# Where a two-block transformer tower takes the quantisation steps of its last layer's weights: fewer in the value, output and last projections, more in the feed-forward

## The chip, the cores and the metric

The kernel runs on all 8 cores of one Trainium2 chip. Each core takes 2 of the 16 sequences and the whole set of weights, and no core talks to another. The time is that of the slowest core in device microseconds, from the start of the program to its end.

A core has five engines with queues of their own: PE (TensorE, matrix products and transpositions), DVE (VectorE), ACT (ScalarE), POOL (GpSimd) and SP (SyncE, which here only issues transfers). Each queue runs in the order in which it is written, and the queues wait for each other by semaphores. PE's results go to eight PSUM banks. DVE and ACT read them from there.

## The reference

A state-space kernel makes 128 tokens for each sequence, a class token is put before them, and the tower of two blocks follows. Cut to what matters:

```
h = s4d(x)                                      # 16 sequences x 128 tokens x 1024
h = concat(cls_tok, h)
h = h + attention(layernorm(h))                 # 32 heads, causal; Wq, Wk, Wv, Wo
h = h + low_rank_ffn(layernorm(h))              # 1024 -> U1 -> 256 -> V1 -> 2 x 2752,
                                                # silu(gate) * up, -> U2 -> 256 -> V2 -> 1024
h = h + layernorm(h) @ weight.T + bias          # the "last projection", 1024 x 1024
h = h + mx_ffn(layernorm(h))                    # w_gate, w_up: 2752 x 1024; w_down: 1024 x 2752

mx_linear(x, w) = mx_qdq(x) @ mx_qdq(w).T
mx_qdq(x): for each group of 32 numbers, a shared power of two from the group's largest,
           each number divided by it, rounded to 4 exponent and 3 mantissa bits,
           clipped, and multiplied back
```

The weights of `mx_ffn` are known before anything else is computed, so their `mx_qdq` can be done at any time ahead of the last layer. That is what the change moves about.

## The kernel before

Activations stand transposed: `hT[:, k]` holds 128 features by T = 257 columns (two times 128 tokens and the class column), k = 0 to 7. A projection of 1024 by 1024 is 8 units; a unit is 8 products of 128x128 weights with 128x257 activations (in the trace 16 matmuls, since the products are of 32-bit floats), which go to one PSUM bank. The order of the program is: state-space part; `v` (value projection, 8 units); `att` (16 rounds: 8 tiles of heads by 2 sequences, with the query and key units between them); `tail` (2 rounds); `wo` (output projection with the first residual, 8 units); a layer norm; `u1` (the two rank-256 products, kept in `pT`); `ffn` (22 blocks f of 128 features: gate and up units, then `down`, the products with U2); `v2` (second residual); a layer norm; `wl` (last projection, third residual); a layer norm; `mx` (the quantised layer).

**The steps.** The 67 pieces of the quantised layer's weights are 43 of gate and up (128 rows by 1024) and 24 of down (8 row blocks by pieces of 1024, 1024 and 704 columns). Each piece goes through a chain over all five queues, and a "step" p is one turn of that chain, in which DVE works on three pieces at once:

```
SP    load piece p+2 into one of 4 buffers       once DVE has clipped piece p-2
DVE   L301 group maximum of piece p              128x1024, waits for the load
DVE   L297 clip piece p-2 to fp8                 waits for POOL's scaling of p-2
DVE   L812, L283 scales (128x32)
POOL  L288, L292 scales (128x32), L717 scale piece p      128x1024
ACT   L1261 widen piece p-2 to bf16              waits for DVE's clip
DVE   L823 multiply piece p-3 by its scales      waits for ACT's widening
PE    L1532 transpose the piece (8 matmuls), ACT L1242/L1245 copy it out of its one PSUM bank
```

Pieces whose last DVE part falls in `att` are transposed by a DMA instead of PE and ACT. `turns(...)` are PE's transpositions with ACT's copies (`keep`). `TURNS` is worked out from the same table: a piece is turned two points after its step at the earliest, at most one to a point (2 in `v`, 3 in `v2`, none in `att`, `tail` and `wl`, all that are left at `end`).

**What sets the order.** `piece_points` (L118) is a table written by hand: for each point of the program it says how many steps are taken there, 70 in all (67 pieces and a lag of 3). Every queue reads it: `steps(...)` on DVE and POOL, `widen(...)` on ACT, `turns(...)` on PE and ACT, and the loop over `POINTS` on SP, in which the loads of the other weights (`load_chunk`, five slots) stand behind the pieces' loads of the same point.

Around the change:

- `v`: ACT takes the unit out of PSUM (L1361), lays out the rows (`value_rows`), copies a turned piece, then widens one. PE's next transposition waits for ACT's copy, since they share one bank.
- `wo`: DVE does the step, then the residual (L1058). POOL adds up the blocks and their squares for the layer norm (`add_block`, L732 and L737), then does its part of the step. After the last unit POOL subtracts the mean from half of the blocks (`centre`, L743).
- `u1`: DVE does a step, then multiplies the product by the reciprocal deviation (L1122), and again. PE's first gate unit waits for both products.
- `ffn`: for each f DVE multiplies silu(gate) with up (L1130), then does a step. ACT makes the silu (L1448), copies the turned piece, widens.
- `wl`: DVE does the step, then the residual (L1055, L1058). POOL as in `wo`.

Of the kernel before, what the change touches and what calls it, by code (L numbers as in the profile page):

```python
# [26 lines left out]
KD = D // P  # L27
# [6 lines left out]
KR = RK // P  # L34
NF = (FF + P - 1) // P
# [82 lines left out]
def piece_points():  # L118
    at, n = {}, 0

    def put(point, count):
        nonlocal n
        at[point] = (n, min(n + count, PIECES + ROUND_LAG))
        n = min(n + count, PIECES + ROUND_LAG)

    for c in range(8):
        put(("s4d", c), 0)
    for m in range(KD):
        put(("v", m), 2 if m == 3 else 1)
    for g in range(GROUPS):  # L130
        put(("att", g), 1)
    for i in range(2):
        put(("tail", i), 1)
    for m in range(KD):
        put(("wo", m), 1)
    for m in range(KR):
        put(("u1", m), 1)
    for f in range(NF):
        put(("ffn", f), 0 if f == NF // 2 else 1)
    put(("v2",), 1)  # L140
    for m in range(KD):
        put(("wl", m), 1 if m < 6 else 0)
    put(("end",), 0)
    for f in range(7):
        put(("mx", f), 1 if f < LATE_STEPS else 0)
    assert n == PIECES + ROUND_LAG
    return at
# [5 lines left out]

PVB, QB, SQS_BANK = 6, 7, 5
POINTS = piece_points()


# [4 lines left out]
def by_dma(p):  # L162

    return POINTS["att", 0][0] <= p + ROUND_LAG < POINTS["att", GROUPS - 1][1]
# [145 lines left out]
def tower(nc, io, out_d, mem):  # L310
# [181 lines left out]
    for f in range(NF):  # L492
        units += [("mgate", f, "act"), ("mup", f, "dve")]
    units += [("down", m, "dve") for m in range(KD)]
    U = {(kind, m): n for n, (kind, m, _) in enumerate(units)}

    def unit_bank(kind, m):
        ring = ATT_UNIT if kind in "vqk" else UNIT
        return ps[:, ring[U[kind, m] % len(ring)]]
# [32 lines left out]
    def turned(p):  # L532

        if not by_dma(p):
            order = [q for point in POINTS for q in TURNS[point]]
            return sem["q_turned"], order.index(p) + 1
        return dma_turned[p % DQ], 16 * sum(1 for q in range(p % DQ, p + 1, DQ) if by_dma(q))
# [251 lines left out]
    def _(v):  # L789
# [327 lines left out]

        with_norm("wo", BO, 1)
        for m in range(KR):
            steps("u1", m)  # L1120
            v.wait_ge(sem["unit_ready"], U["u1", m] + 1)
            v.tensor_tensor(pT[:, m], unit_bank("u1", m)[:, 0:T], r, ALU.mult).then_inc(sem["unit_dve"], 1)  # L1122
        v.wait_ge(*turned(max(q for q in range(2, PIECES, DQ) if by_dma(q))))
        for f in range(NF):
            n = block_rows(f)
# [858 lines left out]
```

## Time and profile before

| | |
|---|---|
| median of 3 runs | 556.51 us (553.7 to 568.99) |
| profiled execution, its own time | 555.13 us |
| its span on the slowest core (core 6) | 553.4 us |
| spans of the other cores | 546.8 to 551.4 us |
| PE busy | 429.0 us (78%) |
| DVE busy | 402.0 us (73%) |
| POOL busy | 266.7 us (48%) |
| ACT busy | 244.9 us (44%) |
| chain that ended last, by engine | PE 35%, DVE 22%, DVE's queue 14%, issue 14%, ACT 7% |

In the trace the stages of core 6 lie so: `v` from 85 to 128 us, `att` and `tail` to 239, `wo` to 270, layer norm and `u1` to 288, `ffn` to 376, `v2` and its layer norm to 394, `wl` to 432, its layer norm and the quantisation of its result to 457, `mx` to the end. No engine is busy throughout. Which one sets the pace differs from stage to stage, so a stage is read by itself: the queue that has no gap, or the wait in which the pacing queue stands.

### The profile page before, as it was taken

How to read it: one execution, taken by the hardware profiler on the slowest of the kernel's cores; microseconds unless marked ns; L12 is line 12 of the kernel's file. 1: busy time of each engine (PE TensorE's matmuls, PEld its weight loads, DVE VectorE, ACT ScalarE, POOL GpSimd, SP SyncE). 2: the span in 40 equal slices, each digit the busy share in tenths (PEclk: the TensorE clock that was granted, in tenths of full speed). 3: DMA queues.
4: the chain of work that ended last, by engine and by line, in shares of the span. 5: the costliest groups of instructions: out<-in, count | busy, mean ns of one | idle time of the engine just before them, and what ended most of it. 6: DMA issues, size and time to landing. Idle time of an engine off the chain costs nothing.

```text
span 553.4 us, 10542 instructions; the slowest of 8 cores (546.8 to 553.4 us)
## 1 busy us (share of the span) xinstructions
PE 429.0 (78%) x3054; PEld 356.0 (64%) x3054; DVE 402.0 (73%) x840; ACT 244.9 (44%) x471; POOL 266.7 (48%) x344
## 2 busy tenths in 40 slices
PE   0047859969999999789659789986894467898877
PEld 0036747858899898768447567765784346787745
DVE  4989578984677767878877787876699475777731
ACT  3735331557556555655426556553233063522200
POOL 3649902664664565559834555567268303100000
PEclk9986897979999999999989999998898777999969
DMA  5600001589899879868526576676061001000001
GB/s 144 222 0 1 4 1 39 155 263 206 205 224 225 208 214 215 201 182 265 183 76 168 178 253 217 234 232 224 35 220 35 1 4 62 2 2 2 1 31 47
DMA packets 37687, 71.64 MB, mean 129 GB/s; under 512 B 19968, under 2 KB 21248, under 8 KB 37632
## 3 DMA queue, kind: packets, MB, share of 16 engines
q1 hardware_dynamic: 37632, 70.98, 44.8%
q8 instruction: 26, 0.43, 0.4%
q14 instruction: 29, 0.24, 0.1%
HBM read 65.72 MB, written 1.05 MB: 121 GB/s over the span
## 4 chain that ended last, share of the span: by engine, by line
PE 35%; DVE 22%; DVEq 14%; issue 14%; ACT 7%; DMA 4%; POOL 4%; SPq 0%; ACTq 0%; POOLq 0%
PE ps L1552 16%; DVEq L814 8%; PE ps L1874 4%; DVE quant L297 4%; DMA quant<-wgu 3%; PE ps L1693 3%; PE ps L1669 2%; DVE quant L301 2%; POOL quant L717 1%; ACT work L1448 1%; PE ps L1617 1%; POOL ln_t L737 1%; PE ps L1680 1%; PE ps L1618 1%; PE ps L1532 1%
## 5 line engine op out<-in xcount | busy, mean ns | idle before, releaser
L717 POOL TENSOR_TENSOR quant<-quant 128x1024 f32<-128x1024 f32 (+1 forms) x67 | 123.9, 1849 | 10.0 <-POOL quant L292 0.2
L1552 PE MATMUL ps<-yT_t,ring 128*128 128x257 f32 x416 | 94.0, 381 | 1.5 <-POOL yT_t L743 1.5
L1261 ACT ACTIVATE mx_weights<-quant 128x1024 bf16<-128x1024 fp8e4 (+2 forms) x59 | 52.5, 902 | 76.7 <-DVE quant L297 76.7
L1552 PEld LDWEIGHTS ps<-yT_t,ring 128*128 128x128 f32 x416 | 77.8, 191 | 12.4 <-issue 1.9
L301 DVE TENSOR_REDUCE quant<-quant 128x32 f32<-128x1024 f32 (+1 forms) x67 | 78.5, 1172 | 6.6 <-DMA quant<-wgu 5.9
L288 POOL TENSOR_SCALAR quant<-quant 128x32 int32<-128x32 int32 (+1 forms) x67 | 22.5, 336 | 110.9 <-DVE quant L283 109.8
L297 DVE TENSOR_SCALAR quant<-quant 128x1024 fp8e4<-128x1024 f32 (+3 forms) x81 | 64.9, 802 | 4.2 <-POOL quant L717 2.6
L1552 PE MATMUL ps<-pz,ring 128*128 128x257 f32 (+1 forms) x208 | 52.7, 401 | 8.3 <-DVE pz L1122 5.6
L1552 PE MATMUL ps<-mx_weights,ring 128*128 128x257 f32 x224 | 56.5, 409 | 1.0 <-DVE mx_weights L1021 1.0
L1552 PEld LDWEIGHTS ps<-pz,ring 128*128 128x128 f32 (+1 forms) x208 | 40.9, 199 | 16.0 <-issue 9.3
L1552 PEld LDWEIGHTS ps<-mx_weights,ring 128*128 128x128 f32 x224 | 45.0, 206 | 8.5 <-issue 1.6
L1532 PE MATMUL ps<-identb_t,mx_weights 128*128 128x128 bf16 (+1 forms) x392 | 32.7, 226 | 23.0 <-ACT mx_weights L1242 14.6
L1552 PE MATMUL ps<-pz,mx_weights 128*128 128x257 bf16 (+1 forms) x352 | 44.9, 284 | 5.1 <-DVE yT_t L1196 3.7
L1532 PEld LDWEIGHTS ps<-identb_t,mx_weights 128*128 128x128 bf16 (+1 forms) x392 | 25.9, 101 | 35.3 <-issue 32.5
L1552 PEld LDWEIGHTS ps<-pz,mx_weights 128*128 128x128 bf16 (+1 forms) x352 | 34.9, 102 | 12.0 <-issue 6.2
L783 POOL COPY acls_t<-yT_t 128x1 f32<-128x1 f32 (+1 forms) x22 | 5.2, 235 | 69.5 <-DVE yT_t L1196 69.1
L1578 PE MATMUL ps<-ident_t,mx_weights 128*128 128x128 f32 x48 | 10.0, 379 | 36.9 <-DVE mx_weights L899 26.8
L823 DVE TENSOR_TENSOR mx_weights<-mx_weights,ps 128x1024 bf16<-128x1024 bf16 (+2 forms) x59 | 34.2, 590 | 2.5 <-ACT mx_weights L1261 2.1
L1578 PEld LDWEIGHTS ps<-ident_t,mx_weights 128*128 128x128 f32 x48 | 8.2, 202 | 38.3 <-issue 38.3
L1245 ACT ACTIVATE mx_weights<-ps 128x1024 bf16<-128x1024 bf16 (+1 forms) x24 | 21.7, 913 | 22.9 <-PE ps L1532 22.7
L576 POOL TENSOR_TENSOR mx_weights<-mx_weights 128x2048 f32<-128x2048 f32 x8 | 30.8, 3881 | 0.0
L1242 ACT ACTIVATE mx_weights<-ps 128x1024 bf16<-128x1024 bf16 x27 | 27.4, 1015 | 4.6 <-PE ps L1532 4.6
(263 smaller groups left out, 832.6 us busy)
## 6 DMA issues: line engine op xcount, KB each, us to landing
quant<-wgu SPq DMA_DIRECT2D x43, 512.0 KB, 5.0
quant<-wd SPq DMA_DIRECT2D x16, 512.0 KB, 4.6
ring<-v SPq DMA_DIRECT2D x12, 512.0 KB, 6.4
ring<-wv SPq DMA_DIRECT2D x8, 512.0 KB, 11.9
ring<-wq SPq DMA_DIRECT2D x8, 512.0 KB, 5.5
ring<-wk SPq DMA_DIRECT2D x8, 512.0 KB, 5.6
ring<-wo SPq DMA_DIRECT2D x8, 512.0 KB, 5.9
ring<-wl SPq DMA_DIRECT2D x8, 512.0 KB, 5.3
```

The costliest lines, as they stand in the source:

```text
L288: return v.tensor_scalar(scale.bitcast(I32), amax.bitcast(I32), float(EXP_TINY), float(-(7 << 23)), ALU.max, ALU.add)
L297: return v.tensor_scalar(q8, x, 240.0, -240.0, ALU.min, ALU.max, saturate=False)
L301: return v.tensor_reduce(amax, x, AX.X, ALU.max, apply_absolute_value=True)
L576: return engine.tensor_tensor(slots_[c % len(slots_)].rearrange("p h (k m) -> p h k m", k=8), p1[:, :, :, None].to_broadcast((P, HC, 8, 16 ...
L717: pool.tensor_tensor(x, x, per_group(inverse), ALU.mult).then_inc(sem["q_scaled"], 1)
L814: v.drain()
L823: last = v.tensor_tensor(out, out, g[:, :, :, None, :].to_broadcast((P, k, width // MG, MG // 2, 2)), ALU.mult)
L1242: last = a.activation(wgu[:, m], bank, ACT.Copy)
L1261: last = a.activation(out, q8[:, mid % 2, at:at + k * width].rearrange("p (k m) -> p k m", k=k), ACT.Copy)
L1532: last = pe.transpose(bank[0:n, k], source, identb[:])
L1552: last = pe.matmul(unit_bank(kind, m)[0:rows_, 0:T], lhs(k), rhs(k), start=k == ks[0], stop=k == ks[-1])
L1874: last = pe.matmul(unit_bank("down", m)[:, 0:T], wd[0:n, f, P * m:P * m + P], aqT[0:n, f, 0:T], start=f == 0, stop=f == NF - 1)
```

## The change

It has two parts. The table takes one step less at `v` (unit 3 had two), one less at `wo` (none at the last unit), two less at `wl` (none at units 4 and 5), and four more at `ffn` (blocks 4, 11 and 18 have two each; 11 had none). `att`, `tail`, `u1`, `v2` and `mx` keep their counts, but other pieces fall on them: from unit 4 of `v` to `wo` a point has a piece one number lower than before, from `u1` to block 3 of `ffn` two lower, from block 5 to 10 one lower, from block 12 one higher and from block 19 to `wl` two higher. Of the transpositions, `v` has one less (three), and `v2` one more (three). And on DVE alone, the two steps of `u1` stand behind both multiplications instead of one before each.

```
@@ piece_points
     for m in range(KD):
-        put(("v", m), 2 if m == 3 else 1)
+        put(("v", m), 1)
...
     for m in range(KD):
-        put(("wo", m), 1)
+        put(("wo", m), 1 if m < KD - 1 else 0)
...
     for f in range(NF):
-        put(("ffn", f), 0 if f == NF // 2 else 1)
+        put(("ffn", f), 2 if f in (4, 11, 18) else 1)
     put(("v2",), 1)
     for m in range(KD):
-        put(("wl", m), 1 if m < 6 else 0)
+        put(("wl", m), 1 if m < 4 else 0)
@@ block.vector
         for m in range(KR):
-            steps("u1", m)
             v.wait_ge(sem["unit_ready"], U["u1", m] + 1)
             v.tensor_tensor(pT[:, m], unit_bank("u1", m)[:, 0:T], r, ALU.mult).then_inc(sem["unit_dve"], 1)
+        for m in range(KR):
+            steps("u1", m)
```

Since one line is added at 1122 and one taken away at 1120, everything from 1122 on stands one line lower in the changed file (L1552 is L1553 there), and the multiplications L1122 are L1121.

On PE in the value projection, from unit 5 to unit 7 (L1552 the unit's products, L1639 and L1640 the transpositions of the values, L1532 those of pieces), there stood before:

```order
L1552 MATMUL ps<-mx_weights,ring 128x257 x8
L1639 MATMUL ps<-ident_t,mx_weights 128x128 x2
L1640 MATMUL ps<-ident_t,mx_weights 128x128
L1532 MATMUL ps<-identb_t,mx_weights 128x128 x16
L1552 MATMUL ps<-mx_weights,ring 128x257 x8
L1639 MATMUL ps<-ident_t,mx_weights 128x128 x2
L1640 MATMUL ps<-ident_t,mx_weights 128x128
L1532 MATMUL ps<-identb_t,mx_weights 128x128 x8
```

and now:

```order
L1553 MATMUL ps<-mx_weights,ring 128x257 x8
L1640 MATMUL ps<-ident_t,mx_weights 128x128 x2
L1641 MATMUL ps<-ident_t,mx_weights 128x128
L1533 MATMUL ps<-identb_t,mx_weights 128x128 x8
L1553 MATMUL ps<-mx_weights,ring 128x257 x8
L1640 MATMUL ps<-ident_t,mx_weights 128x128 x2
L1641 MATMUL ps<-ident_t,mx_weights 128x128
L1533 MATMUL ps<-identb_t,mx_weights 128x128 x8
```

The two pieces that were turned one behind the other after unit 5 are now turned after units 5 and 6.

On DVE from the end of the second layer norm (L1046) to the first block of the feed-forward (L1130, now L1131), before:

```order
L1046 SCALAR_TENSOR_TENSOR ln_t<-ln_t 128x257
L301 TENSOR_REDUCE quant<-quant 128x32
L297 TENSOR_SCALAR quant<-quant 128x1024
L812 TENSOR_SCALAR ps<-quant 128x32
L283 TENSOR_SCALAR quant<-quant 128x32
L823 TENSOR_TENSOR mx_weights<-mx_weights,ps 128x1024
L1122 TENSOR_TENSOR pz<-ps,ln_t 128x257
L301 TENSOR_REDUCE quant<-quant 128x32
L297 TENSOR_SCALAR quant<-quant 128x1024
L812 TENSOR_SCALAR ps<-quant 128x32
L283 TENSOR_SCALAR quant<-quant 128x32
L823 TENSOR_TENSOR mx_weights<-mx_weights,ps 128x1024
```

and now:

```order
L1046 SCALAR_TENSOR_TENSOR ln_t<-ln_t 128x257
L1121 TENSOR_TENSOR pz<-ps,ln_t 128x257 x2
L301 TENSOR_REDUCE quant<-quant 128x32
L297 TENSOR_SCALAR quant<-quant 128x1024
L812 TENSOR_SCALAR ps<-quant 128x32
L283 TENSOR_SCALAR quant<-quant 128x32
L823 TENSOR_TENSOR mx_weights<-mx_weights,ps 128x1024
L301 TENSOR_REDUCE quant<-quant 128x32
L297 TENSOR_SCALAR quant<-quant 128x1024
L812 TENSOR_SCALAR ps<-quant 128x32
L283 TENSOR_SCALAR quant<-quant 128x32
L823 TENSOR_TENSOR mx_weights<-mx_weights,ps 128x1024
```

Both multiplications now stand ahead of both steps; ACT's and PE's order around them is unchanged.

On DVE from block 4 of the feed-forward to block 5, now (before, the five rows from L301 to L823 stood there once):

```order
L1131 SCALAR_TENSOR_TENSOR work<-ps,b_t,work 128x257
L301 TENSOR_REDUCE quant<-quant 128x32
L297 TENSOR_SCALAR quant<-quant 128x1024
L812 TENSOR_SCALAR ps<-quant 128x32
L283 TENSOR_SCALAR quant<-quant 128x32
L823 TENSOR_TENSOR mx_weights<-mx_weights,ps 128x1024
L301 TENSOR_REDUCE quant<-quant 128x32
L297 TENSOR_SCALAR quant<-quant 128x1024
L812 TENSOR_SCALAR ps<-quant 128x32
L283 TENSOR_SCALAR quant<-quant 128x32
L823 TENSOR_TENSOR mx_weights<-mx_weights,ps 128x1024
L1131 SCALAR_TENSOR_TENSOR work<-ps,b_t,work 128x257
```

Two steps follow each other with nothing between them.

## Rows read from the trace of the kernel before

**Rows 1.** Stretches: length; PE, PEld, DVE, ACT, POOL busy; PEclk, DMA share, GB/s.

```profile
106.00:111.00 5.00, 5.00 (x26) 4.05 (x24) 4.72 (x7) 2.08 (x6) 3.48 (x5) 1.00 0.49 139
...
116.00:121.00 5.00, 4.39 (x17) 3.68 (x18) 4.39 (x9) 2.44 (x3) 2.66 (x4) 0.50 0.94 290
...
124.00:239.00 115.00, 110.11 (x687) 98.30 (x686) 82.29 (x210) 66.54 (x150) 62.75 (x73) 1.00 0.85 207
```

**Rows 2.** Timeline of PE, value projection: start us, us, line, operation, [idle before].

```profile
107.40 3.64 PE L1552 MATMUL ps<-mx_weights,ring 128*128 128x257 f32 x16
...
116.61 1.01 PE L1532 MATMUL ps<-identb_t,mx_weights 128*128 128x128 bf16 x8 [3.66 <-ACT mx_weights L1242]
117.42 5.79 PE L1552 MATMUL ps<-mx_weights,ring 128*128 128x257 f32 x16
```

**Rows 3.** Timeline of DVE, value projection, two steps one behind the other.

```profile
109.69 1.22 DVE L301 TENSOR_REDUCE quant<-quant 128x32 f32<-128x1024 f32 x1
110.82 1.81 DVE L297 TENSOR_SCALAR quant<-quant 128x1024 fp8e4<-128x1024 f32 x1
...
113.52 1.21 DVE L301 TENSOR_REDUCE quant<-quant 128x32 f32<-128x1024 f32 x1
```

**Rows 4.** Timeline of POOL, end of the output projection.

```profile
271.53 0.32 POOL L288 TENSOR_SCALAR quant<-quant 128x32 int32<-128x32 int32 x1
...
274.24 2.23 POOL L743 TENSOR_TENSOR yT_t<-hT_t,ln_t 128x1028 f32<-128x1028 f32 x1
```

**Rows 5.** Timeline of DVE, second layer norm and rank-256 products.

```profile
274.51 2.12 DVE L1033 TENSOR_SCALAR ln_t<-ln_t 128x257 int32<-128x257 int32 x1
276.70 0.29 DVE L1035 TENSOR_SCALAR ln_t<-ln_t 128x257 int32<-128x257 int32 x1
...
280.89 1.22 DVE L301 TENSOR_REDUCE quant<-quant 128x32 f32<-128x1024 f32 x1 [0.16 <-issue]
...
287.42 0.42 DVE L1122 TENSOR_TENSOR pz<-ps,ln_t 128x257 f32<-128x257 f32 x1
```

**Rows 6.** Timeline of PE, rank-256 products and first gate unit.

```profile
276.62 1.98 PE L1552 MATMUL ps<-yT_t,ring 128*128 128x257 f32 x8 [1.49 <-POOL yT_t L743]
...
278.88 3.70 PE L1552 MATMUL ps<-yT_t,ring 128*128 128x257 f32 x16
288.20 3.77 PE L1552 MATMUL ps<-pz,ring 128*128 128x257 f32 x8 [5.62 <-DVE pz L1122]
```

**Rows 7.** Timeline of ACT, from the last widening of `u1` to the first silu.

```profile
286.62 1.06 ACT L1261 ACTIVATE mx_weights<-quant 128x1024 bf16<-128x1024 fp8e4 x1 [1.85 <-DVE quant L297]
290.33 1.28 ACT L1448 ACT_TABLE_LOAD   x1 [2.65 <-PE ps L1552]
```

**Rows 8.** Timeline of DVE, feed-forward: blocks 2 and 3, then 11 to 13.

```profile
299.89 0.49 DVE L1130 SCALAR_TENSOR_TENSOR work<-ps,b_t,work 128x257 f32<-128x257 f32 x1 [0.64 <-ACT work L1448]
...
301.42 0.68 DVE L297 TENSOR_SCALAR quant<-quant 128x1024 fp8e4<-128x1024 f32 x1
...
303.72 0.49 DVE L1130 SCALAR_TENSOR_TENSOR work<-ps,b_t,work 128x257 f32<-128x257 f32 x1 [0.65 <-ACT work L1448]
...
336.65 0.48 DVE L1130 SCALAR_TENSOR_TENSOR work<-ps,b_t,work 128x257 f32<-128x257 f32 x1 [0.55 <-ACT work L1448]
...
341.50 0.48 DVE L1130 SCALAR_TENSOR_TENSOR work<-ps,b_t,work 128x257 f32<-128x257 f32 x1 [0.82 <-ACT work L1448]
```

**Rows 9.** Timeline of PE, last projection and the sums after it.

```profile
393.93 28.06 PE L1552 MATMUL ps<-yT_t,ring 128*128 128x257 f32 x128
431.76 1.20 PE L1563 MATMUL ps<-ln_t,ones_t 128*128 128x257 f32 x2 [9.77 <-POOL ln_t L732]
```

**Rows 10.** Timeline of POOL, last projection: blocks 3 and 6 of the sums.

```profile
416.98 0.64 POOL L732 TENSOR_TENSOR ln_t<-ln_t,hT_t 128x257 f32<-128x257 f32 x1 [0.48 <-DVE hT_t L1058]
...
430.88 0.73 POOL L732 TENSOR_TENSOR ln_t<-ln_t,hT_t 128x257 f32<-128x257 f32 x1
431.57 0.64 POOL L737 TENSOR_TENSOR ln_t<-ln_t,work 128x257 f32<-128x257 f32 x1
```

More of the change, by code:

```diff
@@ L128, in piece_points @@
     for m in range(KD):
-        put(("v", m), 2 if m == 3 else 1)
+        put(("v", m), 1)
     for g in range(GROUPS):
@@ L134, in piece_points @@
     for m in range(KD):
-        put(("wo", m), 1)
+        put(("wo", m), 1 if m < KD - 1 else 0)
     for m in range(KR):
@@ L138, in piece_points @@
     for f in range(NF):
-        put(("ffn", f), 0 if f == NF // 2 else 1)
+        put(("ffn", f), 2 if f in (4, 11, 18) else 1)
     put(("v2",), 1)
     for m in range(KD):
-        put(("wl", m), 1 if m < 6 else 0)
+        put(("wl", m), 1 if m < 4 else 0)
     put(("end",), 0)
@@ L1119, in _ @@
         for m in range(KR):
-            steps("u1", m)
             v.wait_ge(sem["unit_ready"], U["u1", m] + 1)
             v.tensor_tensor(pT[:, m], unit_bank("u1", m)[:, 0:T], r, ALU.mult).then_inc(sem["unit_dve"], 1)
+        for m in range(KR):
+            steps("u1", m)
         v.wait_ge(*turned(max(q for q in range(2, PIECES, DQ) if by_dma(q))))
```

## The prediction

> **What bounds the kernel now.** I read the profile in this order: the times of the engines in each stage, to see that none is the bound throughout; the chain of waits, which changes hands between PE, DVE, ACT and POOL; and then the timelines of each stage that the change touches, to find which queue sets its pace. A step is worth nothing where its queue has slack, and its whole length where it has none.
>
> In the value projection PE should be continuous. A unit takes 3.64 us, but after unit 5 PE turns two pieces, and the second waits 3.66 us for ACT to copy the first out of the one bank [rows 2]. ACT is late because it stands in widenings that wait for DVE, one more of them than there are units. After the gap the next unit takes 5.79 us, not 3.64 [rows 2], and over 116 to 121 us the granted clock is 0.50, which is the 1.2 GHz level, against 1.00 before the gap and in all of attention [rows 1]. From there to 239 us PE is busy 110 of 115 us [rows 1], so attention goes at PE's pace and whatever is won or lost before it is carried through.
>
> In the output projection, POOL is the late one: its last step runs from 271.53 to 274.24, and only then does it begin the centring, 2.23 us long [rows 4]. PE's first rank-256 product waits 1.49 us for that [rows 6]. DVE's shift L1033 in the norm takes 2.12 us, the same kind and size right behind it 0.29 [rows 5]. L1033 began at 274.51, just after the centring, and ended with it at 276.6 [rows 4, 5].
>
> Between the norm and the feed-forward DVE does two steps from 280.89, with the multiplications between and behind them; the second is at 287.42 [rows 5], though its product had been ready at 282.6 [rows 6]. PE waits 5.62 us and then runs its first 8 matmuls in 3.77 us, against 1.98 for the same number above [rows 6].
>
> In the feed-forward the period of a block is 303.72 - 299.89 = 3.83 us [rows 8]: DVE's multiplication and maximum, its clip, ACT's widening, ACT's silu, DVE again. DVE waits for the silu at each block, 0.64 and 0.65 us. Blocks 11, which has no step, and 12 together take 4.85 us [rows 8].
>
> In the last projection PE does its 128 matmuls in 28.06 us to 422.0 and then waits 9.77 us for POOL's sums [rows 9]. POOL and DVE with six steps are the bound: from block 3 of the sums to block 6 POOL takes 430.88 - 416.98 = 13.90 us [rows 10], 4.63 each.
>
> **Value projection: one step less.** Now each unit from 5 on has one transposition behind it, and ACT has no second widening ahead of it. PE went from the end of unit 5 (107.40 + 3.64 = 111.04) to the start of the next at 117.42, 6.38 us. The transpositions of the values and one piece remain, at most 1.0 us (the slow one in rows 2 alone took 1.01). That saves 5.4, and 5.79 - 3.64 = 2.15 for the clock: **-7.5 us**. The least it can be is the wait alone, -3.7; the most -7.5. I take the full value, since after the change nothing that ACT does between the two turns waits for DVE: DVE clips a piece in each 3.83 us [rows 3], PE's unit takes 3.64, and with its transpositions behind it some 4.4. DVE then has 7 us less in hand when attention begins, but also one step less to do. Cover: the loads. The query and key weights stand on SP's queue behind the pieces' loads, and move up with them.
>
> **Output projection and u1.** Without the last step, POOL centres at about 271.5 instead of 274.24: 2.7 earlier. The wait of 1.49 goes, L1033 finds the port free and saves 1.8, and the last residual comes earlier by up to half a microsecond. The norm then ends near 278.5. The second product ends at 282.6 less about 2.2 (the wait, and an earlier start), 280.4, and the multiplication behind it near 280.8. So PE may start its gate unit near 281, not 288.20. But that is not what counts, because of ACT: its queue has both widenings of `u1` ahead of the first silu, and these wait for DVE's clips. DVE begins its two steps at about 280.8, where it began them before, 280.89 [rows 5]. The last widening thus stays where it was, 286.62 with 1.06 us [rows 7]. What changes is the next: the table load of the silu no longer waits for PE till 290.33 but follows at 287.6: **-2.7 us**. The bounds are 0 (the load still late) and -6.6 (all by which the second multiplication comes earlier, 287.42 to 280.8).
>
> **Feed-forward: four steps more.** Each step in a double block begins when the one before it ends. Two such steps in the value projection are 113.52 - 109.69 = 3.83 us apart, with a clip of 1.81 us [rows 3] where the clip takes 0.68 in a single one [rows 8]: the second clip begins while POOL scales the piece of the first and waits for its end. ACT's silu of the next block stands behind both widenings, so the whole of it comes on top of the period. Blocks 4 and 18: 2 x 3.83 = 7.7. Block 11: before, the blocks 11 and 12 took 341.50 - 336.65 = 4.85 us [rows 8]; now 3 x 3.83 = 11.5; 6.6 more. Together **+14.3 us**. From below: with the clip at 0.68 a step costs 2.70 and the sum is 14.3 - 3 x 1.13 = 10.9; from above, see the slow rival, 22. I take 3.83, because the row is of the same two steps in the same order. PE has slack here.
>
> On the shared port the Trainium skill (SBUF — State Buffer, "Who interferes with whom") has a rule that speaks against doubling: DVE's second port pair is also POOL's, held as an exclusive lock for a whole instruction, and a DVE instruction in a two-port mode that comes second is blocked entirely. By that rule the trace agrees: 1.81 against 0.68 us. Without a lock the sum would be the 10.9 given above.
>
> **Last projection: two steps less.** After block 3 of the sums POOL has the step of unit 3, then nothing but sums: 4.63, and then two blocks of 0.73 + 0.64 = 1.37 [rows 10]. Block 6 begins at 416.98 + 4.63 + 2.74 = 424.35 instead of 430.88: -6.5. PE gets one transposition more after `v2` and so ends its units later than 422.0, but has until 425.1 for it. Its wait of 9.77 us shrinks to about one, so the sums that follow run in under the 1.20 us of rows 9 for a pair; that can give back up to 1.2 more over four pairs. **-7.0 us**, between -5.5 (PE later than thought) and -7.7.
>
> All else keeps its count. Sum: -7.5 - 2.7 + 14.3 - 7.0 = **-2.9 us**. On the profiled execution's own 555.13 us that gives 552.2. That execution lies 1.4 below the median of the three runs and 1.4 above the fastest, so I predict **552 us**, and let the range carry those 2 us.
>
> **The rivals.**
>
> 1. *Doubles slower, the kernel slower than before.* While DVE does two steps PE has nothing: its gap after a double is the usual half microsecond and 3.8 on top. After 3.66 us of waiting PE ran at half clock [rows 2], and after 5.62 us again [rows 6]. A block of the feed-forward is some 3.3 us of PE in a period of 3.83 (an estimate: 1.98 for its 8 matmuls [rows 6], half of 1.01 for a turn at full clock, half a block's matmuls for the products with U2). At half clock it is more than the period, and if PE's lead of about one block doesn't cover it, each of the three doubles loses up to 2.5 us more: +7.5, 559.7. It decides from 1 us in each double (2.9 / 3). Against: PE may begin 7 us earlier and ACT only 2.7, so PE comes in with a block in hand. The Trainium skill (TensorE: Matmul & The Clock Gate, "Why this matters for your kernels") likewise says that idle gaps between bursts of matmuls drop the array to its low clock; the trace agrees, as in rows 2. Chance 0.12.
>
> 2. *The loads hold the value projection's gain.* At 116 to 121 us the DMA engines are 0.94 busy at 290 GB/s [rows 1], and the change asks for the same bytes up to 7 us earlier. If attention begins when the weights are there and not when PE is, half of the 7.5 goes: 556. For: 0.85 busy all through attention [rows 1]. Against: from 106 to 111 us they are 0.49 busy at 139 GB/s [rows 1], and the first query weights are now issued there. Chance 0.13.
>
> 3. *Doubles cheap.* The second step fits partly into DVE's 0.65 us of waiting, or its clip doesn't meet POOL: 10.9 or less in place of 14.3, so 548.8. Chance 0.15.
>
> 4. *The move in `u1` does nothing* (what the change says doesn't come about), since ACT's widenings still stand ahead of the first silu and PE's early gate unit waits behind them: 2.7 less gain, 555. Chance 0.1.
>
> **How the numbers follow.** The forecast itself has 0.5. Its own terms reach from 549.5 to 555. With the rivals 2 to 4 the span is 548.8 to 556, and half of the first reaches 558; adding the scatter between runs, the range is **546 to 558**. A measurement of this kernel tells about 2% (11 us) from no change. Faster by over 2% needs below 545.4, which is the cheap doubles together with everything else at its best end: 0.05. Slower by over 2% needs above 567.6, the first rival twice over: 0.03. Same: 0.92.
>
> **What the changed kernel's profile would show.** Right: no wait of 3.7 us on PE between value units, attention from about 121 us instead of 128.4; POOL's centring of the second norm right behind the step of `wo` 6, L1033 near 0.3 us; both L1121 before 281 less the shift, and the table load right behind a widening; periods of about 7.7 us at blocks 4, 11 and 18 with clips near 1.8 us; PE's wait before the third sums about 1 us. Wrong: a gap on PE in attention for a load; periods well above 7.7 us, or blocks after a double that are longer than 3.83 with PE's clock at 0.5; a maximum L301 that waits for its load in a double.

## The result, and the profile after

The changed kernel takes **554.8 us** (median of 18 runs, 551.5 at best), the kernel before 556.5 in runs beside it: a ratio of **0.9953**, 95% interval 0.9935 to 0.997. By the ratio that is 2.6 us faster (1.7 to 3.6), by the medians 1.8, and either way well within 2%. The prediction was 552.0 us, with a range of 546 to 558.

In some executions of either kernel, the profiled one of the changed kernel among them, cores of one die or both show a lower granted clock (here 0.88 on cores 4 and 5, against 0.92 to 0.93) and run longer, so the ratio leaves such executions out, and the stage lengths after are the medians of cores 0 to 3, with the rows of core 0, while before all eight cores count.

An "act" below is DVE's multiplication of silu(gate) with up (L1130, L1131 after). The stages are cut at operations of DVE: the first of the first norm, the first softmax maximum, the first residual of the output projection, the first and the last act of the feed-forward, the norms ahead of and behind the last projection, the first act of the second feed-forward.

| us, median over cores | before | after | difference | predicted |
|---|---|---|---|---|
| first norm and value projection | 57.4 | 49.1 | -8.3 | -7.5 |
| attention | 99.1 | 103.1 (102.2 to 103.7) | **+4.0** | 0 |
| output projection, norm, u1 | 52.4 | 48.2 | -4.2 | -2.7 |
| feed-forward, first to last act | 78.2 | 92.7 | +14.5 | +14.3 |
| to the next norm | 18.0 | 17.6 | -0.4 | 0 |
| last projection | 43.4 | 36.0 | -7.4 | -7.0 |
| to the first act behind it | 26.9 | 26.4 | -0.5 | 0 |
| all of these | 375.5 | 373.5 | -2.0 | -2.9 |

(The medians are taken line by line, so they add up only roughly.)

**Value projection.** PE, the answer to [rows 2]: there is no wait any more, and the unit behind the transpositions is at full clock, 3.70 us instead of 5.79. The first query unit starts at 121.19, 36.8 us after the norm's first operation.

```profile
111.90 0.61 PE L1533 MATMUL ps<-identb_t,mx_weights 128*128 128x128 bf16 x8
112.34 3.70 PE L1553 MATMUL ps<-mx_weights,ring 128*128 128x257 f32 x16
...
121.19 3.70 PE L1553 MATMUL ps<-yT_t,ring 128*128 128x257 f32 x16
```

The stretches, columns as in [rows 1]: PE is busy almost without a break from 106 us to 214 (92.18 of the last 93 us), at a granted clock of 1.00. The loads do not hold PE: the DMA engines are 0.89 and 0.88 busy in the two stretches shown of the value projection, where [rows 1] have 0.49 and then 0.94. What is new stands at the end: from 214 on, the clock is 0.83 on this core.

```profile
106.00:111.00 5.00, 5.00 (x26) 4.37 (x25) 4.08 (x10) 3.81 (x8) 2.88 (x5) 1.00 0.89 299
...
116.00:121.00 5.00, 5.00 (x38) 4.48 (x37) 4.92 (x6) 3.98 (x9) 3.43 (x4) 1.00 0.88 286
121.00:214.00 93.00, 92.18 (x575) 82.65 (x572) 68.37 (x168) 53.45 (x120) 54.31 (x63) 1.00 0.91 226
214.00:224.00 10.00, 8.07 (x47) 7.42 (x47) 8.30 (x23) 5.86 (x14) 5.00 (x7) 0.83 0.83 194
```

**Output projection and `u1`.** POOL centres at 267.58, right behind the step of unit 6:

```profile
265.70 1.91 POOL L717 TENSOR_TENSOR quant<-quant 128x1024 f32<-128x1024 f32 x1
267.58 2.19 POOL L743 TENSOR_TENSOR yT_t<-hT_t,ln_t 128x1028 f32<-128x1028 f32 x1
```

On DVE the shift L1033 takes 0.30 us, where [rows 5] have 2.12. The wait for POOL is not all gone: the operation ahead of the shift, L1030, now ends 0.15 us behind the centring and takes 1.05 us (0.30 to 0.81 before). DVE's two steps of `u1` follow at 276.75, behind both multiplications:

```profile
268.87 1.05 DVE L1030 TENSOR_SCALAR ln_t<-ln_t 128x257 f32<-128x257 f32 x1
269.99 0.30 DVE L1033 TENSOR_SCALAR ln_t<-ln_t 128x257 int32<-128x257 int32 x1
...
276.75 1.21 DVE L301 TENSOR_REDUCE quant<-quant 128x32 f32<-128x1024 f32 x1
```

On ACT the table load stands right behind the second widening, where in [rows 7] 2.65 us lay between them:

```profile
282.47 1.06 ACT L1262 ACTIVATE mx_weights<-quant 128x1024 bf16<-128x1024 fp8e4 x1 [1.85 <-DVE quant L297]
283.55 1.28 ACT L1449 ACT_TABLE_LOAD   x1
```

**Doubles** (blocks with two steps). DVE in blocks 4 and 5 of the feed-forward, the answer to [rows 8]. From act to act 309.11 - 301.39 = 7.72 us; the first clip takes 0.69, the second 1.80. The next block has 3.90. The doubles at 11 and 18 took 7.54 and 7.38, with second clips of 1.5 to 2.1 and 1.5 to 1.6 us by core.

```profile
301.39 0.48 DVE L1131 SCALAR_TENSOR_TENSOR work<-ps,b_t,work 128x257 f32<-128x257 f32 x1 [0.71 <-ACT work L1449]
...
302.92 0.69 DVE L297 TENSOR_SCALAR quant<-quant 128x1024 fp8e4<-128x1024 f32 x1
...
305.62 1.80 DVE L297 TENSOR_SCALAR quant<-quant 128x1024 fp8e4<-128x1024 f32 x1
...
309.11 0.48 DVE L1131 SCALAR_TENSOR_TENSOR work<-ps,b_t,work 128x257 f32<-128x257 f32 x1 [0.72 <-ACT work L1449]
...
313.01 0.48 DVE L1131 SCALAR_TENSOR_TENSOR work<-ps,b_t,work 128x257 f32<-128x257 f32 x1 [0.72 <-ACT work L1449]
```

PE waits 4.45 us there and starts again at a lower clock (four matmuls in 1.61 us instead of 1.09). That costs nothing, since the period behind it is the usual 3.90.

```profile
310.00 0.61 PE L1533 MATMUL ps<-identb_t,mx_weights 128*128 128x128 bf16 x8 [4.45 <-ACT mx_weights L1243]
310.44 1.61 PE L1769 MATMUL ps<-work,ring 128*128 128x257 f32 x4
```

One of the signs that the prediction named as "wrong" did appear: in the double at block 11 the maximum waits for its load, 0.2 to 0.6 us on five of the eight cores. It costs nothing there, since the clip behind it waits for the end of POOL's scaling in any case: the double takes 7.54 us on all eight. A wait of the same kind ahead of the doubles, at block 3, stands before and after (up to 1.81 us before, 0.20 to 1.53 after). Core 1, block 11:

```profile
333.08 0.89 DVE L301 TENSOR_REDUCE quant<-quant 128x22 f32<-128x704 f32 x1 [0.33 <-DMA quant<-wd]
333.88 1.71 DVE L297 TENSOR_SCALAR quant<-quant 128x1024 fp8e4<-128x1024 f32 x1
```

**Last projection.** PE waits 0.32 us for POOL, where [rows 9] have 9.77, and the first pair of sums takes 0.67 instead of 1.20.

```profile
400.07 29.51 PE L1553 MATMUL ps<-yT_t,ring 128*128 128x257 f32 x128
429.90 0.67 PE L1564 MATMUL ps<-ln_t,ones_t 128*128 128x257 f32 x2 [0.32 <-POOL ln_t L732]
```

**The end of attention**, which I had taken as unchanged. DVE in the last-but-one `head_out`, first before, then after (core 0 of each):

```profile
231.27 0.16 DVE L1088 TENSOR_TENSOR den_t<-ps,mx_weights 128x4 f32<-128x4 f32 x1
231.35 0.28 DVE L1089 TENSOR_TENSOR mx_weights<-mx_weights 128x128 f32<-128x128 f32 x1
...
231.80 0.27 DVE L1093 TENSOR_TENSOR mx_weights<-mx_weights,ps 128x128 f32<-128x128 f32 x1
```

```profile
228.06 0.16 DVE L1088 TENSOR_TENSOR den_t<-ps,mx_weights 128x4 f32<-128x4 f32 x1 [0.44 <-issue]
228.14 1.92 DVE L1089 TENSOR_TENSOR mx_weights<-mx_weights 128x128 f32<-128x128 f32 x1
```

POOL's scaling, before and after:

```profile
231.56 1.91 POOL L717 TENSOR_TENSOR quant<-quant 128x1024 f32<-128x1024 f32 x1
```

```profile
228.00 1.91 POOL L717 TENSOR_TENSOR quant<-quant 128x1024 f32<-128x1024 f32 x1
```

Before, L1089 begins 0.21 us ahead of the scaling and takes 0.28 us. After, DVE stands idle for 0.44 us that no semaphore explains ("issue"), begins 0.14 us behind it, and ends 0.15 us behind its end. This is so on all eight cores. PE then waits 2.68 us for this head, where it had waited 0.84, and comes back at half clock, four matmuls in 1.92 us:

```profile
230.65 1.05 PE L1694 MATMUL ps<-mx_weights 128*128 128x33 f32 x8 [2.68 <-DVE mx_weights L1093]
...
232.82 1.92 PE L1710 MATMUL ps<-mx_weights,ring 128*128 128x257 f32 x4
```

That L1089, with two inputs in SBUF (the memory on the chip in which the tiles stand), ends with POOL's operation agrees with the Trainium skill (SBUF — State Buffer, "Who interferes with whom"), by which a DVE instruction with two SBUF inputs contends with a POOL instruction that reads SBUF. L1093, with one input in PSUM, takes its 0.27 us also where it begins in the middle of the scaling, as at 231.80 above.

**Where the idle comes from.** A drain is an instruction of DVE's stream that computes nothing. Counting all of DVE's instructions in their order, waits and drains included, both kernels show such an idle at numbers 60 + 128k, wherever a drain stands just ahead of the number, and in the kernel before also at 956, between two operations of under 0.2 us. Before, core 0:

```profile
198.12 0.29 DVE L1098 TENSOR_TENSOR mx_weights<-mx_weights,ps 128x128 f32<-128x128 f32 x1 [0.53 <-issue]
...
270.81 0.42 DVE L1024 TENSOR_TENSOR ln_t<-ln_t,ps 128x257 f32<-128x257 f32 x1 [0.44 <-issue]
...
388.80 0.29 DVE L1030 TENSOR_SCALAR ln_t<-ln_t 128x257 f32<-128x257 f32 x1 [0.43 <-issue]
432.95 0.30 DVE L1035 TENSOR_SCALAR ln_t<-ln_t 128x257 int32<-128x257 int32 x1 [0.42 <-issue]
```

These are number 573 (572 is its wait, a drain ahead of that), 828, 1212 and 1340. Taking one step out of the value projection moves all that follows forward, and number 700 becomes L1088. The idle is some 0.35 us beyond the usual: L1098 has 0.16 elsewhere. In every kernel profiled here, and on all eight cores, each idle of DVE over 0.38 us that no semaphore explains stands at such a number or right behind it.

### The profile page after: what moved, and what is told of

Its sections match the earlier page's. It is cut to its first block, busy times and chain, and to the rows that moved or that the text cites. A ratio compares the mean times of both kernels' runs of the same rounds, so it can differ in the third digit from the quotient of the medians.

```text
span 567.0 us, 10542 instructions; the slowest of 8 cores (546.1 to 567.0 us)
## 1 busy us (share of the span) xinstructions
PE 455.9 (80%) x3054; PEld 377.9 (67%) x3054; DVE 402.5 (71%) x840; ACT 245.3 (43%) x471; POOL 265.7 (47%) x344
## 3 DMA queue, kind: packets, MB, share of 16 engines
HBM read 65.72 MB, written 1.05 MB: 118 GB/s over the span
## 4 chain that ended last, share of the span: by engine, by line
PE 41%; DVE 17%; DVEq 14%; issue 12%; ACT 6%; DMA 6%; POOL 4%; SPq 0%; ACTq 0%; POOLq 0%
PE ps L1553 23%; DVEq L814 8%; PE ps L1875 4%; DVE quant L297 4%; DMA quant<-wgu 3%; PE ps L1670 3%; PE ps L1694 2%; DMA quant<-wd 2%; DVE quant L301 1%; PE ps L1681 1%; ACT work L1449 1%; PE ps L1618 1%; POOL mx_weights L576 1%; DVEq L1143 1%; DVE quant L1160 1%
## 5 line engine op out<-in xcount | busy, mean ns | idle before, releaser
L1553 PE MATMUL ps<-yT_t,ring 128*128 128x257 f32 x416 | 105.0, 414 | 0.0
L1553 PEld LDWEIGHTS ps<-yT_t,ring 128*128 128x128 f32 x416 | 85.6, 210 | 13.4
L301 DVE TENSOR_REDUCE quant<-quant 128x32 f32<-128x1024 f32 (+1 forms) x67 | 78.6, 1173 | 3.0 <-DMA quant<-wgu 2.0
L297 DVE TENSOR_SCALAR quant<-quant 128x1024 fp8e4<-128x1024 f32 (+3 forms) x81 | 66.9, 827 | 3.2 <-POOL quant L717 1.6
L1533 PE MATMUL ps<-identb_t,mx_weights 128*128 128x128 bf16 (+1 forms) x392 | 36.1, 241 | 31.4 <-ACT mx_weights L1243 19.7
L1553 PE MATMUL ps<-mx_weights,ring 128*128 128x257 f32 x224 | 59.6, 426 | 1.3 <-DVE mx_weights L1021 1.3
L1533 PEld LDWEIGHTS ps<-identb_t,mx_weights 128*128 128x128 bf16 (+1 forms) x392 | 28.3, 108 | 44.9 <-issue 41.8
L1553 PE MATMUL ps<-pz,ring 128*128 128x257 f32 (+1 forms) x208 | 55.7, 418 | 3.1 <-ACT pz L1455 2.2
L1553 PEld LDWEIGHTS ps<-mx_weights,ring 128*128 128x128 f32 x224 | 47.0, 215 | 9.3 <-issue 1.7
L1553 PEld LDWEIGHTS ps<-pz,ring 128*128 128x128 f32 (+1 forms) x208 | 42.9, 208 | 12.4 <-issue 5.5
L1553 PE MATMUL ps<-pz,mx_weights 128*128 128x257 bf16 (+1 forms) x352 | 44.8, 283 | 4.3 <-DVE yT_t L1197 2.9
L1553 PEld LDWEIGHTS ps<-pz,mx_weights 128*128 128x128 bf16 (+1 forms) x352 | 34.9, 102 | 11.0 <-issue 5.3
L823 DVE TENSOR_TENSOR mx_weights<-mx_weights,ps 128x1024 bf16<-128x1024 bf16 (+2 forms) x59 | 34.2, 591 | 5.8 <-ACT mx_weights L1262 5.1
L1077 DVE TENSOR_REDUCE mx_t<-ps 128x4 f32<-128x516 f32 x16 | 11.1, 695 | 33.2 <-PE ps L1670 33.2
L1399 ACT ACTIVATE mx_weights<-ps,mx_t 128x129 f32<-128x129 f32 x64 | 18.3, 369 | 26.4 <-DVE mx_t L1079 26.4
```

Of the source, the lines that this page charges most:

```text
L297: return v.tensor_scalar(q8, x, 240.0, -240.0, ALU.min, ALU.max, saturate=False)
L301: return v.tensor_reduce(amax, x, AX.X, ALU.max, apply_absolute_value=True)
L823: last = v.tensor_tensor(out, out, g[:, :, :, None, :].to_broadcast((P, k, width // MG, MG // 2, 2)), ALU.mult)
L1533: last = pe.transpose(bank[0:n, k], source, identb[:])
L1553: last = pe.matmul(unit_bank(kind, m)[0:rows_, 0:T], lhs(k), rhs(k), start=k == ks[0], stop=k == ks[-1])
```

## The experiments

All but `before_shift6` start from the changed kernel with one drain more at DVE's start. Stage lengths are medians of the eight cores and, but for `before_shift6`, are compared with `shift1`. All ratios to the kernel before lie within 2% of 1.

**shift1** and **before_shift6**: is it the place in the stream?

```diff
+            v.drain()                 # before_shift6: six of them, in the kernel before
             v.wait_ge(sem["iotas"], 5)
```

> The changed kernel with one instruction more on DVE, a drain at the very start, where DVE waits for POOL anyway. Theory A (place in DVE's instruction stream): on every core, before and after, DVE shows an idle of some 0.35 us with no releaser at the instructions that stand 60 + 128k in its stream, wherever a drain stands just ahead (before: numbers 572, 828, 1212, 1340; after: 700, 1340, 1468). In the changed kernel number 700 is the first operation of the last-but-one head's output, which starts 0.35 us late; the next one, 0.28 us elsewhere, then comes just behind the start of POOL's scaling, takes 1.92 us, and PE waits 2.7 us and runs on at half clock. With one instruction more the idle falls on the drain, under a running operation: that operation is back at 0.28 us, from the first softmax maximum to the first residual 99.1 to 100.7 us instead of 102.2 to 103.7, and the kernel is 2 to 4 us faster than the changed one, a ratio to before of 0.988 to 0.992. Theory B (the attention meets its weight loads or PE's clock because it starts 8 us earlier): nothing changes, 102.2 to 103.7 us and a ratio of 0.995.

> The kernel before with six drains more at DVE's start. By theory A number 572 in its stream is now the first operation of the ninth head's output, behind a drain; it should start 0.35 us late, the next one should take 1.9 us instead of 0.28, and, if DVE has no slack in this part of attention, from the first maximum to the first residual 101.1 us instead of 99.1: 2 us slower, a ratio of 1.003 to 1.004; with slack 1.000. Theory B: no operation changes, ratio 1.000.

`shift1`: attention 99.4 to 99.5 us on seven cores and 100.5 on one; L1090, the same operation a line lower, is back at 0.28 us (core 0):

```profile
226.15 0.16 DVE L1089 TENSOR_TENSOR den_t<-ps,mx_weights 128x4 f32<-128x4 f32 x1
226.23 0.28 DVE L1090 TENSOR_TENSOR mx_weights<-mx_weights 128x128 f32<-128x128 f32 x1
```

`before_shift6`: the idle is at the ninth head, as foretold, and the product takes 1.93 us (core 0; the same on all eight):

```profile
199.77 0.16 DVE L1090 TENSOR_TENSOR den_t<-ps,mx_weights 128x4 f32<-128x4 f32 x1 [0.44 <-issue]
199.84 1.93 DVE L1091 TENSOR_TENSOR mx_weights<-mx_weights 128x128 f32<-128x128 f32 x1
```

Its attention takes 99.9 to 100.0 us on three cores and 102.6 to 102.7 on five, where 101.1 was expected. The slow product alone thus costs 0.8 us here; on the five, PE's clock falls more than 20 us later, behind a wait of 1.5 us that all eight cores have. Ratios to before: 0.9921 (0.9895 to 0.9947) for `shift1` and 1.0023 (1.0002 to 1.0045). So theory A holds for the place: one drain moves the loss out and six bring it into the old kernel.

What it is worth in all is less sure. In the profiled execution of `shift1` the 3.7 us are given back: the sum over the stages is 373.4 us against 373.5, with 0.8 more in the output projection, 0.8 in the feed-forward, 1.3 before the next norm and 0.6 in the last projection. The traces show what goes with each. Some 0.35 us of the first is the same idle, now at number 828 in the norm. In the feed-forward DVE waits for its load at block 3, 0.37 to 2.69 us by core (0.20 to 0.54 on cores 0 to 3 of the changed kernel). The last two go with PE's clock: the way to the next norm takes 17.7 us at a mean granted clock of 0.89 on core 5 and 19.2 at 0.74 on core 1, the last projection 36.0 us at 0.95 on core 1 and 37.8 at 0.87 on core 5. The changed kernel has such cores too (1, 6 and 7). By the times `shift1` is 1.8 us faster than the changed kernel, where 2 to 4 were expected, and the two intervals overlap.

**u1_back**: DVE's order in `u1` undone.

```diff
         for m in range(KR):
+            steps("u1", m)
             v.wait_ge(sem["unit_ready"], U["u1", m] + 1)
             v.tensor_tensor(pT[:, m], ...)
-        for m in range(KR):
-            steps("u1", m)
```

> As shift1, but with DVE's order in u1 as in the kernel before (step, multiplication, step, multiplication). The prediction's account: all of the gain between the last projection of attention and the feed-forward (from the first residual to the first act 52.4 us before, 48.2 after) comes from the table load that no longer waits for the second multiplication, so undoing the order costs 2.7 us or more, 50.9. The rival account: the step taken out of the output projection alone gives 3.6 (the norm 1.8 earlier, the shift in it 2.12 us to 0.30), the order some 0.5: 48.8 us.

From the first residual to the first act 49.8 us against 49.0: the order is worth 0.8, not 2.7. PE's wait does come back in full at the table load (core 2):

```profile
280.05 1.28 ACT L1449 ACT_TABLE_LOAD   x1 [2.65 <-PE ps L1553]
```

But the new order has a price that the prediction left out. With both multiplications ahead of them, the steps start 40.4 us behind the first residual in `shift1` and 38.5 here (core 0), and the second clip takes 1.81 us there and 1.47 here. Ratio to before 0.992 (0.9896 to 0.9944), the same as `shift1`.

**wo_back**: `put(("wo", m), 1)` again, and blocks 4 and 11 alone doubled.

> As shift1, with the step behind the last output block back on and block 18 of the feed-forward with one step instead of two. Account of the trace: the step holds POOL's centring for 2.7 us, the centring holds DVE's shift, and everything up to the first act follows: from the first residual to the first act 52.3 us instead of 49.05 (3.3 more), the feed-forward 3.5 less: no difference to shift1, so the step is worth as much as its double costs. The prediction's account, in which the widenings ahead of the first silu bound this stage: under 1 us more up to the first act, 3.5 us less in the feed-forward, 2.5 us faster than shift1.

To the first act 51.9 us, 2.9 more; the feed-forward 89.6, 3.9 less. POOL's centring and DVE's shift stand as in the kernel before (core 1):

```profile
267.18 2.24 POOL L743 TENSOR_TENSOR yT_t<-hT_t,ln_t 128x1028 f32<-128x1028 f32 x1
```

```profile
267.45 2.12 DVE L1034 TENSOR_SCALAR ln_t<-ln_t 128x257 int32<-128x257 int32 x1
```

So the step is what held this stage, as the trace's account had it, and the prediction's is refuted. That account's expectation of no gain was 1 to 1.6 us off: with the step left in, the stages take 371.8 us instead of 373.4, ratio 0.9895 (0.9847 to 0.9943, from two executions only).

**v_back**: `put(("v", m), 2 if m == 3 else 1)` again, and block 11 single.

> As shift1, with the second step of value unit 3 back and block 11 of the feed-forward with one step instead of two. The prediction's mechanism: PE's wait of 3.7 us between value units and the unit at half clock after it return, from the norm to the first softmax maximum 57.4 us instead of 49.5 (7.5 to 8.3 more), and the double at block 11 gives back 3.6: in all 4 to 4.6 us slower than shift1, a ratio to before near 1.000. Rival (the loads hold the value stage): less than 4 us come back and the sum is 0.

The value stage is back at 57.3 us (7.7 more) and the feed-forward 4.4 shorter. But attention takes 102.6 to 102.7 us on seven cores, which neither expectation had: the stages take 6.7 us more than in `shift1` instead of 4 to 4.6, and 3.2 of them are attention's. The ratio is 1.0039 (1.001 to 1.0068, from three executions). Here number 444 is the last product of a step, and the fourth head's product falls 0.15 us behind POOL's start at 167.71 (core 1):

```profile
167.00 0.69 DVE L823 TENSOR_TENSOR quant<-quant,ps 128x1024 bf16<-128x1024 bf16 x1 [0.29 <-issue]
167.78 0.16 DVE L1089 TENSOR_TENSOR den_t<-ps,mx_weights 128x4 f32<-128x4 f32 x1
167.86 1.91 DVE L1090 TENSOR_TENSOR mx_weights<-mx_weights 128x128 f32<-128x128 f32 x1
```

That costs 0.6 us on the core where nothing else happens (core 5, 100.0 us against 99.4). On the others PE's clock falls 50 us later, behind a wait of 1.5 us that all cores have. PE on core 1 and then on core 5, the same matmuls:

```profile
224.19 1.89 PE L1695 MATMUL ps<-mx_weights 128*128 128x33 f32 x8
225.89 4.33 PE L1711 MATMUL ps<-mx_weights,ring 128*128 128x257 f32 x10
```

```profile
223.28 1.05 PE L1695 MATMUL ps<-mx_weights 128*128 128x33 f32 x8 [0.48 <-DVE mx_weights L1094]
224.17 2.42 PE L1711 MATMUL ps<-mx_weights,ring 128*128 128x257 f32 x10
```

What decides whether a core drops there is open: in the kernel before none of eight did, in `shift1` one, in `before_shift6` five, here seven, in the changed kernel three of six (cores 4 and 5 left out), and no run was made for it.

**wl_back**: `1 if m < 6 else 0` for `wl`, and block 11 alone doubled.

> As shift1, with the steps of units 4 and 5 of the last projection back, and of the three doubles only that at block 11 left. By the prediction's terms: from the norm before the last projection to the one behind it 43.4 us instead of 36.0 to 37.8, from the first act to the last 85 to 86 instead of 93 (two doubles at 3.83 less), together within 1 us of shift1: the two steps gain what two doubles cost. If a double cost only its 2.7 us without the wait for POOL, this kernel would be 2 us slower than shift1.

Last projection 43.1 us, feed-forward 86.3, all stages 373.1 (shift1 373.4); ratio 0.9912 (0.988 to 0.9945). As expected: what two doubles cost (7.2 us), two steps there give, 6.5 against `shift1`, within the 1 us allowed.

**clip_first**: in the second step of a double the clip ahead of the maximum.

```diff
+                late = point[0] in ("ffn", "u1") and p > steps_at(*point)[0]
                 if p < PIECES:
-                    v.wait_ge(x_in[p % XS], ...); group_max(v, ..., amax)
+                    if not late: widest()        # the wait and the maximum, put into a function
                 ...                              # the clip of p - 2 and its scales
+                if p < PIECES and late: widest()
```

> As shift1, but in the second step of each double of the feed-forward and of u1 DVE does the clip ahead of the maximum. If a double costs 3.83 us because its second clip (1.8 us) meets POOL's scaling, the clip now starts ahead of the scaling, takes 0.68 us, and the period of a double falls from 7.66 to between 6.2 and 6.7 us; the first act comes about 1 us earlier: 3.5 to 5.5 us faster than shift1 in all. Rival: the second clip waits for something else (POOL's result or ACT's widening), it only moves, and the period stays within 0.3 us of 7.66.

The second clip takes 0.69 us (0.52 in the double at block 18, whose piece is narrower) and the doubles 6.47, 6.19 and 6.30 us. But the block behind each takes 4.63, 4.18 and 4.63 instead of 3.90, 3.90 and 3.99 on most cores, as POOL is now later against DVE and the *next* clip meets it (1.25 us, core 7):

```profile
298.89 0.69 DVE L297 TENSOR_SCALAR quant<-quant 128x1024 fp8e4<-128x1024 f32 x1
...
303.95 1.25 DVE L297 TENSOR_SCALAR quant<-quant 128x1024 fp8e4<-128x1024 f32 x1
```

So the port theory of the double's price holds, and nearly half of the gain goes into another wait of the same kind. Ratio 0.9871 (0.9844 to 0.9898), stages 370.1 us. In `u1` it brought nothing.

**silu_ahead**, **ahead_clip**, **best**: ACT's order.

```diff
         turns("u1", 0); widen("u1", 0); turns("u1", 1)
-        widen("u1", 1)
+        silu(0)
+        widen("u1", 1)
         for f in range(NF):
-            silu(f)
             turns("ffn", f)
+            if f + 1 < NF: silu(f + 1)
             widen("ffn", f)
```

> As shift1, with another order on ACT: the first silu ahead of the second widening of u1, and in the feed-forward the silu of block f + 1 ahead of the widening of block f. Theory: the period of 3.90 us is the loop act, maximum, clip, widening, silu (0.48 + 1.21 + 0.68 + 1.06 + 0.46 us); without the widening in it DVE (3.2 us of work) or PE (3.3 to 3.4) sets it. Periods of 3.3 to 3.5 us, doubles 7.1, the first act 2 us earlier; the feed-forward 83 to 86 us instead of 93: 8 to 12 us faster than shift1. Rival: the loads of the pieces are the bound as soon as DVE is faster (DVE waits 0.7 to 2.8 us for one at block 4 already): under 4 us.

> As silu_ahead, and DVE's clip ahead of its maximum in the second step of each double, as in clip_first, where it was worth 2 to 3 us. If both hold, 10 to 14 us faster than shift1, the fastest of all. If the loads or PE bound the feed-forward by then, no more than 0.5 us from silu_ahead.

> The same kernel as ahead_clip, for an interval: its profiled run had 538.7 to 543.0 us by core in silu_ahead's and its own trace against 545.6 to 550.5 in shift1's, so a ratio to before of 0.979 to 0.985.

> ahead_clip with the last step of the output projection back in its place and two doubles instead of three. From wo_back: the step there costs 2.85 us up to the first act, and a double of this order 3.3 (7.0 us in place of 3.7); so 0 to 1.5 us faster than ahead_clip, 540 to 545 us where before is at 555, a ratio of 0.975 to 0.983. If the two numbers are not additive, it is equal to ahead_clip.

`silu_ahead`: the first act comes 2.2 us earlier, but the periods of blocks 0 to 9 mostly stay at 3.82 and only later ones fall to some 3.3 to 3.7; the feed-forward takes 89.6 us and not 83 to 86. DVE no longer waits for ACT. It reaches its clip sooner, meets POOL's scaling there, and the clip takes 1.41 us instead of 0.68 (core 7):

```profile
285.23 0.48 DVE L1132 SCALAR_TENSOR_TENSOR work<-ps,b_t,work 128x257 f32<-128x257 f32 x1
285.63 1.21 DVE L301 TENSOR_REDUCE quant<-quant 128x32 f32<-128x1024 f32 x1
286.75 1.41 DVE L297 TENSOR_SCALAR quant<-quant 128x1024 fp8e4<-128x1024 f32 x1
```

```profile
285.70 1.91 POOL L717 TENSOR_TENSOR quant<-quant 128x1024 f32<-128x1024 f32 x1
```

The slack of the loop hid the port; both expectations, PE or the loads as next bound, missed it. The loads have a part all the same: in the feed-forward DVE waits for them 1.6 to 7.6 us in all by core, against 0.7 to 2.7 in `shift1`. Ratio 0.9867 (0.9829 to 0.9904, from two executions), stages 367.3 us, 6.1 less than `shift1` where 8 to 12 were expected. `ahead_clip` gave no ratio the first time, with one execution to compare (544.7 us; stages 366.6), and 0.9901 (0.9877 to 0.9925) the second, short of the 0.979 to 0.985 expected: no gain over `silu_ahead` that can be told from none. `best` (the step of the output projection back as well) has **0.9855** (0.9808 to 0.9901), 366.5 us in the stages: the fastest by the point estimate, short of the 0.975 to 0.983 expected, and not told apart from `clip_first` or `silu_ahead`. It is faster than both the kernel before and the changed one, by intervals that do not touch theirs.

## Why the prediction was right in its time, and wrong in two steps

- *Value projection*, -7.5: -8.3 measured; the wait and the slow unit are gone as written. The prediction called 7.5 the most it could be; 0.8 more came. That this is the transpositions behind the slow unit, which the sum left out, was not tested apart. `v_back` confirms the size (7.7).
- *"Attention goes at PE's pace and whatever is won or lost before it is carried through"*: **failed**, +4.0 us. DVE's queue has one place per round where 0.2 us separate a product of 0.28 us from one of 1.92. A step less ahead of it put an idle of the instruction stream there. `shift1` and `before_shift6` show this both ways. On cores 1, 3 and 7 that is 3.1 to 3.5 us, PE's longer wait and its half clock behind it together; the 1.4 more on cores 0, 2 and 6 is the clock a second time, behind a wait of 1.52 us.
- *Output projection and `u1`*, -2.7: -4.2 measured, and the step that **failed** is that DVE begins its two steps "where it began them before". The table load did lose its wait of 2.65 us, but the steps also began 1.5 us earlier, and the two make the 4.2. The norm ended 3.7 us earlier: 1.8 by its earlier start, 1.6 by less waiting for POOL (2.9 in L1030 and the shift before, 1.3 in L1030 now, so not the 1.8 of the shift alone), and some 0.35 by the idle of number 828, which no longer falls there. The multiplications ahead of the steps took 2.1 of that back. So the step taken out is worth 2.9 (`wo_back`) and the order 0.8 (`u1_back`), where the prediction gave the whole to the table load.
- *Feed-forward*, +14.3: +14.5. The doubles took 7.72, 7.54 and 7.38 us against 7.66 predicted, with second clips of 1.5 to 2.1 us where the port theory said so; `clip_first` is its test.
- *Last projection*, -7.0: -7.4; PE's wait fell to 0.32 us, and the faster sums gave back what was named as possible. `wl_back` confirms it.
- *Rivals.* Doubles with a slow PE: the clock did fall, the periods did not grow. Late loads: no gap on PE; the maximum in the double at block 11 did wait for its load, as the prediction's signs of being wrong had it, at no cost. Cheap doubles: no, 7.4 to 7.7. `u1` without effect: nearly, 0.8 us.

So 552 came near the measured time partly by luck: the missing +4 stood against 2.7 us of gains sized too small and 0.9 us in the two stages that were taken as unchanged.

## What to carry to other kernels

Before moving work from one stage to another, price a step by what stands behind it in each place: here one in the value projection is worth 8 us, one at the end of the output projection 3, one in a busy block costs 3.5 to 3.9. Of the three moves one paid, that out of the last projection came out even, and that at the end of the output projection cost about 1 us. Where two engines share a port and a fixed offset of 0.2 us decides who waits, the offset is part of the schedule: write the rows down with their start times, and look at them again after any edit ahead of them. Removing a wait that such a pair hid in (the silu's) shows the port next.

## What the runs showed of the hardware

- DVE stands idle for some 0.35 us at numbers 60 + 128k of its stream, waits and drains counted (60, 572, 700, 828, 956, 1212, 1340, 1468 and 1724 in the two kernels); it shows behind a drain or a wait or between short operations, and not at every such number. One more or one fewer instruction anywhere ahead moves it. The Trainium skill (Runtime: NRT & Kernel Launch, "Instruction fetch mechanics") tells of a stream that is refilled in blocks of 256 instructions at a cost mostly hidden; here the spacing is 128 (700, 828, 956) and the cost 0.35 us in the open. That the fetch is the cause is an inference from the spacing.
- A product of 128x128 with both inputs in SBUF takes 1.90 to 1.93 us instead of 0.28 when it begins 0.13 to 0.16 us behind POOL's scaling, and ends 0.15 us behind it (24 cases, in the changed kernel, `before_shift6` and `v_back`). Begun 0.21 to 0.22 us ahead of the scaling, as in 120 of the 128 cases of the kernel before, it takes 0.28.
